# Transposed queries and keys in halves, VectorE's dependent pairs split into steps, a new order of steps and 41 filler matmuls in place of 113

## What was changed

- A transposition of eight pieces and its copy become two of four pieces each, for the queries of all three attention layers, both times, and for the keys of layer 0. Each half has a signal of its own and, where one is free, a PSUM bank of its own; the score matmuls wait for the half that they read. In layer 0 the second time, both halves stay in one bank and are signalled together. Layer 1 takes pieces 0, 1, 4, 5 and 2, 3, 6, 7 as its halves the second time. Keys of layers 1 and 2 are copied whole, as before.
- Dependent instructions of VectorE get a `yield` between them (`then`, `stats`, the splitting of the maxima, the token shift, the pairs of layer 3), so that a step of the other lane can be issued between them. VectorE's string grows from 143 to 239 steps.
- The strings of all engines are new. TensorE's has 228 steps of the lanes as before, and 41 fillers in place of 113.
- Where the halves hold all four banks, a step names no bank, and no filler can follow it.
- In several places the order of two waits that stand ahead of one instruction is exchanged.

The core of the diff; the rest changes the remaining calls of `then` and `stats` in the same way.

```diff
@@ -61,26 +61,26 @@
-    "pe": "10wwwwwwwww00wwww001001w01ww0ww0ww100101wwwwww01wwww00w1w0ww0ww001010000ww1w0w1100010110101100101w110www10www101w001110w1ww0w1w1ww100w1ww1w0w0wwww100w1wwww001001w0w10w0100w10w0w10www11010110ww1111w01111100111110w1ww110w00w10w10w1wwww10w10w0w1001w0101101ww1101ww0ww0100000101100011101001011010001100001ww1ww0110110w11110w1ww11w0w01w0010011111",
-    "dve": "00000100100101000110011001011110110010100010000100101101010111111111110001010100101011110010011010001100011000010100111101101011010111100101101",
+    "pe": "1wwwwww0w001001010wwwww10100010010010010000101000010110w00011101011001010101110w1001110010110100w1001wwww100010011000010010001ww1www11wwwww110ww1111101111100111110111001ww000110w0101010100010110111ww10w1100001000001001100111010101100001000111111101001111w1011www0100111",
+    "dve": "00000100101011001000000101000110010010010111111001111110000001010000010001100111110101001001111111111111110000000011110110011000010011111100110000011000111110001110000001110100001100010111000111011101100000101111001101011101011101001101111",
-    "pe_l1": "q1 kt2_t qt1_t max_scores1:8 m1_t o_back1 xm1_t",
+    "pe_l1": "q1 kt2_t qt1_t:2 max_scores1:8 m1_t:2 o_back1 xm1_t",
...
+        HALVES = (range(4), range(4, 8))
+        EVENS = ((0, 1, 4, 5), (2, 3, 6, 7))
...
-                def turn_packed(k, src):
+                def turn_packed(k, src, half=None, parts=HALVES):
                     dst = bank(k).bitcast(F16)
-                    for n in range(8):
+                    for n in range(8) if half is None else parts[half]:
                         last = pe.transpose(dst[:, P * n:P * n + P], src[:, P * n:P * n + P], IDH[:, :])
                     return last
 
...
                 pe.wait_ge(sem["lo0"], at("lo0", 1))
-                turn_packed(0, flat(QN0[:, c, :, :])).then_inc(sem["qt0_t"], 1)
+                for half in range(2):
+                    turn_packed((2, 0)[half], flat(QN0[:, c, :, :]), half).then_inc(sem["qt0_t"], 1)
                 yield bank(1)
                 pe.wait_ge(sem["lo0"], at("lo0", 2))
-                open_banks(2, 3).then_inc(sem["opened"], 1)
-                turn_packed(1, KN0[:, c, :, :, :].rearrange("p a g b -> p (a g b)")).then_inc(sem["kt0_t"], 1)
-                yield
-
-                pe.wait_ge(sem["qt0_sb"], at("qt0_sb", 1))
-                pe.wait_ge(sem["kt0_sb"], at("kt0_sb", 1))
-                open_banks(0, 1).then_inc(sem["opened"], 1)
-                yield
+                for half in range(2):
+                    turn_packed((3, 1)[half], KN0[:, c, :, :, :].rearrange("p a g b -> p (a g b)"), half).then_inc(sem["kt0_t"], 1)
+                yield
+
+                for half in range(2):
+                    pe.wait_ge(sem["kt0_sb"], at("kt0_sb", half + 1))
+                    pe.wait_ge(sem["qt0_sb"], at("qt0_sb", half + 1))
+                    open_banks(2 - 2 * half, 3 - 2 * half).then_inc(sem["opened"], 1)
+                    yield
 
 
                 K = 3 * HD0
...
                 pe.wait_ge(sem["nm0"], at("nm0", 1))
-                turn_packed(2, flat(QN0[:, c, :, :])).then_inc(sem["m0_t"], 1)
+                for half in range(2):
+                    last = turn_packed(2, flat(QN0[:, c, :, :]), half)
+                last.then_inc(sem["m0_t"], 1)
...
+                    if p == 0:
+                        pe.wait_ge(sem["m0_sb"], at("m0_sb", 2))
...
                 pe.wait_ge(sem["m0_sb"], at("m0_sb", 1))
                 scores0(0, 0)
-                yield bank(2)[:, D:2 * D]
+                yield
                 scores0(0, 1)
-                yield bank(2)[:, D:2 * D]
+                yield
...
                 pe.wait_ge(sem["lo1q"], at("lo1q", 1))
-                turn_packed(0, flat(QN1[:, c, :, :])).then_inc(sem["qt1_t"], 1)
+                for half in range(2):
+                    turn_packed((0, 2)[half], flat(QN1[:, c, :, :]), half).then_inc(sem["qt1_t"], 1)
                 yield bank(1)
 
                 K1 = 3 * HD1 + 1
-                pe.wait_ge(sem["qt1_sb"], at("qt1_sb", 1))
                 for n in range(8):
                     a, j0, p = n // 4, 2 * ((n // 2) % 2), n % 2
                     if n == 1:
                         pe.wait_ge(sem["kt2_sb"], at("kt2_sb", 1))
+                    if n < 2:
...
-                turn_packed(2, flat(QN1[:, c, :, :])).then_inc(sem["m1_t"], 1)
+                for half in range(2):
+                    turn_packed((2, 3)[half], flat(QN1[:, c, :, :]), half, EVENS).then_inc(sem["m1_t"], 1)
...
                         pe.wait_ge(sem["exp_done1"], u - 1)
+                    if u == 3:
+                        pe.wait_ge(sem["m1_sb"], at("m1_sb", 2))
...
                 pe.wait_ge(sem["lo2q"], at("lo2q", 1))
-                turn_packed(0, flat(QN2[:, c, :, :])).then_inc(sem["qt2_t"], 1)
-                yield bank(1)
+                for half in range(2):
+                    turn_packed(half, flat(QN2[:, c, :, :]), half).then_inc(sem["qt2_t"], 1)
+                yield
                 K2 = 3 * HD2 + 1
-                pe.wait_ge(sem["qt2_sb"], at("qt2_sb", 1))
-                pe.wait_ge(sem["x2_sb"], at("x2_sb", 1))
                 for tg in range(2):
+                    pe.wait_ge(sem["qt2_sb"], at("qt2_sb", tg + 1))
+                    if tg == 0:
+                        pe.wait_ge(sem["x2_sb"], at("x2_sb", 1))
                     for k in range(4):
                         for r in range(2):
                             rows_ = slice(QB2 * r, QB2 * r + K2)
                             last = mm(bank(2 - 2 * tg + r)[:, P * k:P * k + P], QT[rows_, c, 4 * tg + k, :], KT[rows_, c, 4 * tg + k, :],
                                       start=True, stop=True)
                     last.then_inc(sem["max_scores2"], 1)
-                yield
+                    yield
                 pe.wait_ge(sem["max_read2"], at("max_read2", 1))
                 yield bank(2)
                 pe.wait_ge(sem["nm2"], at("nm2", 1))
-                turn_packed(0, flat(QN2[:, c, :, :])).then_inc(sem["m2_t"], 1)
+                for half in range(2):
+                    turn_packed((0, 3)[half], flat(QN2[:, c, :, :]), half).then_inc(sem["m2_t"], 1)
...
                 scores2(0, 1)
+                yield
+                pe.wait_ge(sem["m2_sb"], at("m2_sb", 2))
                 scores2(2)
                 yield bank(0)
...
+                def given(instruction):
+                    instruction.then_inc(sem["dve"], 1)
+                    return own("dve")
+
                 def then(instruction):
-
-                    instruction.then_inc(sem["dve"], 1)
-                    dve.wait_ge(sem["dve"], own("dve"))
+                    n = given(instruction)
+                    yield
+                    dve.wait_ge(sem["dve"], n)
 
                 def stats(src, st, mv, ve, eps, done):
-                    then(dve.bn_stats(st, src))
+                    yield from then(dve.bn_stats(st, src))
                     dve.memset(IDLE_DVE[:, 0:1], 0.0)
-                    then(dve.bn_aggr(mv, st))
+                    yield from then(dve.bn_aggr(mv, st))
                     ts(ve, mv[:, 1:2], eps, None, ALU.add).then_inc(sem[done], 1)
...
                 yield
-                dve.wait_ge(sem["qt0_t"], at("qt0_t", 1))
-                dve.tensor_copy(flat(QT[:, c, :, :]), bank(0).bitcast(F16)).then_inc(sem["qt0_sb"], 1)
-                yield
-                dve.wait_ge(sem["kt0_t"], at("kt0_t", 1))
-                dve.tensor_copy(flat(KT[:, c, :, :]), bank(1).bitcast(F16)).then_inc(sem["kt0_sb"], 1)
+                def copy_half(tile, k, half, ready, done, turned=None):
+                    dve.wait_ge(sem[ready], at(ready, turned or half + 1))
+                    dve.tensor_copy(flat(tile[:, c, 4 * half:4 * half + 4, :]), bank(k).bitcast(F16)[:, 4 * P * half:4 * P * half + 4 * P]).then_inc(sem[done], 1)
+
+                copy_half(QT, 2, 0, "qt0_t", "qt0_sb")
+                yield
+                copy_half(KT, 3, 0, "kt0_t", "kt0_sb")
+                yield
+                copy_half(QT, 0, 1, "qt0_t", "qt0_sb")
+                yield
+                copy_half(KT, 1, 1, "kt0_t", "kt0_sb")
                 yield
 
                 dve.wait_ge(sem["xc_in"], 16)
-                stats(C, STC[:, c, :], MVC[:, c, :], VEC[:, c, :], 1e-5, "c_var")
+                yield from stats(C, STC[:, c, :], MVC[:, c, :], VEC[:, c, :], 1e-5, "c_var")
...
                     ts(hi, nm, 1.0 / M_UNIT, None, ALU.mult).then_inc(sem["m_split"], 1)
+                    yield
                     dve.wait_ge(sem["m_split"], own("m_split"))
                     stt(lo, nm, 1.0 / M_UNIT, hi, ALU.mult, ALU.subtract).then_inc(sem[done], 1)
 
                 dve.wait_ge(sem["max_read1"], at("max_read1", 8))
-                split_in_two(NM[:, c, :], QN1[:, c, :, 3 * HD1 + 1], QN1[:, c, :, 3 * HD1 + 2], "nm1")
-                yield
-                dve.wait_ge(sem["m1_t"], at("m1_t", 1))
```

(101 more changed lines are left out.)

28 lines of the change are left out of this document (16 added, 12 removed), and 10 rows, old and new, of the table SIGNALS.

## The program it belongs to

```python
def layer0(x, ctx):   # 32 query heads, 8 key heads of 8
    scores = einsum('bkgls,..', q, k) / sqrt(8) + mask       # 32 heads of 128 x 128
    return layer_norm(softmax(scores) @ v @ Wo + bo + x) * gamma + beta
def layer1(x, kv):    # 16 heads of 8, the 256 channels are the positions
    attn = softmax(where(kv_mask, (q / sqrt(8)) @ k, -inf))  # 16 heads of 256 x 256
    mean, ex2 = attn @ v, attn @ (v * v)
    std = sqrt(relu(ex2 - mean * mean))
    return (instance_norm(x) * std + mean) * mask
def layer2(x, ctx):   # 16 heads of 16
    k, v = layer_norm(ctx) @ Wk.T, layer_norm(ctx) @ Wv.T
    return x + tanh(gate) * (softmax(where(mask, q @ k / 4, -inf)) @ v @ Wo.T)
def layer3(x, state):  # token shift, five mixes, a scan over tokens with 8 x 8 states, a gated output, a feed-forward part
    for t in tokens:
        a = k[t][:, None] * v[t][None, :]
        out[t] = r[t] @ (u * a + s); s = a + w[t][:, None] * s
    x = x + group_norm(out) * silu(g) @ Wo.T
    return x + sigmoid(xr @ Wr.T) * (relu(xk @ Wk.T) ** 2 @ Wv.T)
```

## The kernel as it stood

| what | us |
| --- | --- |
| median of 3 runs | 163.16 (162.75 to 163.21) |
| span of the profiled execution, slowest core | 161.4 |
| spans of the 8 cores | 160.2 to 161.4 |
| TensorE busy (matmuls), 1289 instructions | 146.2 (91%) |
| of it the filler matmuls of line 857, 113 | 31.5 in one group of the page, 33.8 by the tile that they read |
| VectorE busy, 257 instructions | 117.8 (73%) |
| ScalarE busy, 197 instructions | 92.6 (57%) |
| GpSimd busy, 68 instructions | 35.0 (22%) |

### Its profile

How to read it: one execution, slowest core, us unless ns; L and a number is a source line. 1 busy time by engine, 2 the same in 40 slices (tenths; PEclk the granted TensorE clock), 3 DMA queues, 4 the chain that set the end, 5 groups by cost and what they waited for, 6 DMA issues and landing times.

```text
span 161.4 us, 3267 instructions; the slowest of 8 cores (160.2 to 161.4 us)
## 1 busy us (share of the span) xinstructions
PE 146.2 (91%) x1289; PEld 94.4 (58%) x1289; DVE 117.8 (73%) x257; ACT 92.6 (57%) x197; POOL 35.0 (22%) x68
## 2 busy tenths in 40 slices
PE   6999989979998999998988799979999979998981
PEld 2765645645644464443445565447798958786671
DVE  5078999764799999960046997276849999897773
ACT  2259699986774265799895625622064765506230
POOL 8501010001000104068000000011535734231600
PEclk9999999999999999999999999999999999999999
DMA  5879999810000000000000000000000000000001
GB/s 155 167 211 200 145 191 323 265 63 2 4 0 0 0 4 0 0 6 0 4 0 0 0 4 0 0 4 2 2 0 0 4 0 0 0 4 0 0 0 65
DMA packets 3749, 7.36 MB, mean 46 GB/s; under 512 B 1075, under 2 KB 2323, under 8 KB 3478
## 3 DMA queue, kind: packets, MB, share of 16 engines
q1 hardware_dynamic: 3444, 7.12, 17.8%
q10 hardware_dynamic: 290, 0.04, 0.2%
HBM read 6.89 MB, written 0.26 MB: 44 GB/s over the span
## 4 chain that ended last, share of the span: by engine, by line
PE 57%; DVE 26%; ACT 9%; issue 5%; POOL 2%; DVEq 0%
PE PB L360 15%; PE PB L857 8%; PE PB L583 4%; PE PB L576 4%; PE PB L384 4%; DVE NM L1270 4%; PE PB L733 3%; DVE NM L1356 3%; PE PB L389 2%; DVE PROB L1483 2%; DVE PROB L1479 2%; PE PB L355 2%; PE PB L559 2%; ACT L873 2%; PE PB L679 2%
## 5 line engine op out<-in xcount | busy, mean ns | idle before, releaser
L857 PE MATMUL PB<-OPEN 128*128 128x512 bf16 (+1 forms) x113 | 31.5, 356 | 1.5 <-DVE ONES L1211 1.5
L996 ACT ACTIVATE PROB<-PB 128x512 f32<-128x512 f32 x32 | 17.5, 603 | 4.5 <-PE PB L576 4.5
L1356 DVE TENSOR_REDUCE NM<-PB 128x4 f32<-128x1024 f32 x16 | 18.6, 1217 | 0.2 <-PE PB L559 0.2
L1148 POOL TENSOR_TENSOR RSTD<-VE,NHALF 128x1 f32<-128x1 f32 x6 | 3.5, 581 | 67.7 <-DVE VE L1239 64.2
L857 PEld LDWEIGHTS PB<-OPEN 128*128 128x128 bf16 x113 | 9.9, 100 | 11.9 <-issue 8.1
L866 ACT ACTIVATE PB<-M 128x512 f32<-128x512 f32 (+1 forms) x18 | 14.0, 789 | 2.6 <-PE PB L396 2.3
L1483 DVE TENSOR_TENSOR_SCAN PROB<-WS,PROB 128x512 f32<-128x512 f32 x8 | 11.5, 1440 | 0.3
L866 ACT ACTIVATE OTT<-PB 128x512 f32<-128x512 f32 (+1 forms) x16 | 8.2, 518 | 5.1 <-PE PB L679 1.7
L866 ACT ACTIVATE QN<-PB 128x512 f16<-128x512 f32 (+1 forms) x10 | 5.9, 593 | 7.9 <-PE PB L363 3.9
L944 ACT ACTIVATE PROB<-PB 128x512 f32<-128x512 f32 x16 | 9.3, 591 | 2.0 <-PE PB L466 1.8
L360 PE MATMUL PB<-PROB,W 128*128 128x128 f32 (+2 forms) x72 | 10.3, 282 | 0.1
(11 more groups left out here) (229 smaller groups left out, 314.8 us busy)
## 6 DMA issues: line engine op xcount, KB each, us to landing
W<-in_wall SPq DMA_DIRECT2D x1, 2272.0 KB
W<-in_wall SPq DMA_DIRECT2D x1, 1024.0 KB, 13.0
SEL<-in_sel SPq DMA_DIRECT2D x1, 640.0 KB
XC<-in_xc_in SPq DMA_DIRECT2D x2, 256.0 KB, 8.1
FQ<-in_first_q SPq DMA_DIRECT2D x1, 384.0 KB, 3.1
FKV<-in_first_kv SPq DMA_DIRECT2D x1, 256.0 KB, 3.8
M<-in_masks SPq DMA_DIRECT2D x2, 128.0 KB, 6.1
CXT<-in_turned SPq DMA_DIRECT2D x1, 256.0 KB, 6.3
```

The source lines that it names most:

```text
L857: mm(free, OPEN[:, 0:P], OPEN[:, 0:free.shape[-1]], start=True, stop=True)
L996: act.activation(PROB[:, c, u % 8, :], bank(u % 2), ACT.Exp).then_inc(sem["exp_done1"], 1)
L1356: dve.tensor_reduce(NM[:, c, 16 * a + 8 * p:16 * a + 8 * p + 8].rearrange("p (t u) -> p u t", u=4)[:, j0:j0 + 2, :], pair(2 * (n % 2)).rea ...
```

## Timing with the edit

Slower: a run takes 0.93% more time than it did.

The changed kernel takes 164.57 us (median of 4 runs, 164.25 to 165.2) against 163.17 us before (median of 4): a ratio of 1.0093, with a 95% interval from 1.0071 to 1.0115. It is slower, by 0.9%. The profiled execution took 164.39 us, with spans of 160.5 to 162.0 us. In some executions of these kernels some cores, or a whole die, show a lower granted clock than the others and take longer; medians in us are over all runs, ratios leave the slow ones out.

A forecast was written before the change was run, and what follows sets the result against it. No engine alone but hand-overs between engines on two lanes set the end. Gains of 2.5 to 3, 1 to 1.5 and 0.5 us, less 0.5 to 1 us, gave about 4 us: 163.2 to 159.4 us, range 156.0 to 163.6.

The forecast's parts named there:

- the clock should hold: TensorE's granted clock was claimed to stay at 1.00 (2.4 GHz) with 72 fillers fewer, judged from two stretches.
- the strongest way to a slower kernel: Attention layers: TensorE falls to 1.2 GHz, a loss of about 4 us, to 167 us; chance of slower 0.16.
- The fillers on the chain: TensorE's fillers, 8% of the chain of waits: taking 72 out removes 1 to 1.5 us of real delay.
- The halves: Hand-overs of turn and copy: first scores about 0.67 us sooner, five or six of fourteen on the path, 2.5 to 3 us.
- The split pairs: VectorE's pairs split into steps: single waits there below 0.1 us each, 0.5 us gained in all.
- The sum: Whole kernel: all terms together gain about 4 us, from 163.2 to 159.4 us.

## Afterwards

### Why the kernel became slower, and where the prediction failed

**The main cause is TensorE's clock.** The change takes 72 of 113 filler matmuls out, and all 26 that stood between 14 and 36 us. There TensorE now waits 1.26 and 0.72 us for ScalarE's masks, with 0.41 us of work between 16 and 18 us; between the two waits the granted clock falls from 1.00 to 0.50, that is from 2.4 to 1.2 GHz, groups of f32 matmuls take 1.9 us instead of 1.1 us, and layer 0's output of the second lane comes at 61.1 us instead of 55.9 us. With 36 fillers added to the changed kernel in layer 0 and at the start of layer 1, its halves, pairs and order untouched, the clock in the profiled execution was 1.00 on all cores, and it took 160.36 us where the kernel before took 163.23 us (ratio 0.9824, 0.9765 to 0.9884). With the 26 fillers taken out of the kernel before it took 166.62 us (ratio 1.0208). The Trainium skill, page "TensorE: Matmul & The Clock Gate", section "A second HAM failure mode: psum-queue depth-cycling", tells of a kernel whose short idles between groups of matmuls let the clock swing between its two levels; the trace agrees: 1.26 us of waiting stand right ahead of the fall, and in the kernel before without its 26 fillers it fell after waits of 0.68 and 0.76 us.

**The step that failed: "the clock should hold".** The prediction took it from two stretches of the kernel before: 100 to 120 us, with 1.81 us of fillers, and 156 to 160 us, with TensorE busy for 2.14 of 4 us. Neither bears it. Between 100 and 120 us TensorE has 18.62 us of work, 16.8 us of it real. Between 20 and 40 us, where the fillers were to go, it was busy for 18.19 us, of which 3.82 us were fillers: 14.4 us are real, and the fillers stood in the waits for ScalarE and VectorE. Nor was the first stretch safe by itself: with 53 of the later fillers taken out of the kernel before, three where this stretch had six, the clock fell to 0.50 in the same work (the changed kernel, with 0.98 us of fillers there, kept it). In the second stretch TensorE was busy for 2.00 of the first 2 us and for 0.14 of the next, as its work had ended, and then the clock fell as well (mean 0.72 over the last 1.4 us). The evidence had to come from the stretch that loses its fillers. A fall of the clock in the attention layers stood in the prediction as the strongest way to a slower kernel, with 8 us of cost and 167 us as the time; the mechanism came true with 4.2 us of cost, and the kernel took 164.57 us.

**The fillers on the chain.** They were 8% of the chain of waits, and the prediction counted 1 to 1.5 us as saved without them. No run shows that saving by itself. What the runs show is their worth: cutting 53 of the later ones from the kernel before cost 5.5%, with the clock at 0.50 from 68 to 88 us on the slowest core. An instruction whose result nobody reads can carry the speed of all others.

**Why the fillers could not simply stay.** In layer 0 the four banks of a lane are all held while its halves wait for their copies, so the step names no bank. The Trainium skill, page "PSUM — Partial Sum Buffer", section "PSUM bank collisions raise a hardware error", says that TensorE must not write a bank in the partitions where VectorE reads it, whichever columns they use; no run here tried it. The place is there a little later: once the two query halves are copied, that bank takes fillers, and with them the clock held in 26 of 32 spans.

**The halves.** Counted as 2.5 to 3 us, from scores that start 0.67 us sooner at each hand-over. Undoing them, with the 36 fillers added, lengthened the median span from 157.1 to 159.4 us on cores that kept the clock: 2.3 us. The term was about right, its working less so: half a turn takes 0.41 us where 0.32 us was counted, half a copy 0.416 us where 0.35 us was, and at one place in layer 2 the scores of one lane start 1.00 us after the turn begins, those of the other 1.58 us, against 1.40 us before. Of the 2.3 us, 1.6 us lie between layer 0's and layer 2's outputs.

**The split pairs.** Counted as 0.5 us, from the short waits inside the pairs. Joining them again, with the 36 fillers added, lengthened the median span of such cores from 157.1 to 160.0 us, 2.2 us of it in layer 3. The term was mis-sized by a factor of six: at the place compared in layer 3 the two inputs of one lane's feed-forward part started 0.47 us apart with split pairs and 1.75 us apart with joined ones, as the other lane's statistics ran in between, so what a boundary between two instructions was worth there was the other lane's place in the queue and not the wait between them. Part of this may be the order, which was made for split pairs; an order made for joined ones, that of the kernel before, needs 49.7 us for the last stage, as long as 49.4 us with joined pairs in the new order.

**The new order.** It was not in the sum. Without halves and split pairs, and with 77 fillers, it is 1.7 us slower than the old one with 113, 162.4 against 160.7 us at full clock.

**The sum.** At full clock the changed kernel with 77 fillers gains 3.6 us of span (160.7 to 157.1 us), where the prediction had about 4 us. That the two are close is luck: the split pairs brought 2.4 us more than counted, and the order, which was not counted, cost 1.7 us. Without the added fillers the clock takes 4.2 us back (median span 161.3 us, at a median clock of 0.958). Spans then differ more between cores, from 158.2 to 163.0 us, and the slowest sets the time: 0.6 us more of median span became 1.4 us more of device time.

### What to carry to other kernels

Before fillers are taken out, read TensorE's busy time without them in the very stretch where they stand, not in a stretch that has few, and in cuts short enough to show the gaps; if real work leaves gaps there, run once without them and look at the granted clock by stretch. When a rework takes more banks, check where the fillers find one, and give them the first bank whose copy is done. A change that seems to do nothing or harm can hide a gain: cut the span at a few marks in both traces, and take the stage with the fallen clock apart from the rest.

### What the runs showed of the hardware that was not expected

The clock is granted core by core, and a kernel can stand right at the edge. With the halves undone and 77 fillers, in one execution cores 1, 2, 3, 5 and 6 kept a mean clock of 0.998 to 1.000 (158.7 to 160.3 us), while core 0 had 0.958 (164.0 us) and core 7 had 0.979 (161.6 us), all with the same program. Of 56 spans in the seven runs, 34 kept the clock, and yet no run escaped, since the slowest core counts: the median was 166.51 us with a typical core at 159.9 us. The changed kernel with 36 fillers more is near that edge as well: of its four runs, two had every core at 0.997 or above and took 159.24 and 159.54 us, and two had cores at 0.979 and took 161.18 and 161.6 us.
